# Values' key tiles in other column tiles, and the maxima's addition from VectorE to GpSimd

**Trace summary.** One profiled execution on the slowest core, in us unless ns is written; L12 is line 12 of the kernel. 1 busy time (PEld: TensorE's weight loads), 2 busy tenths in 40 slices (PEclk: granted clock), 3 DMA queues, 4 the chain that ended last, 5 costly groups with the idle time before them and its releaser, 6 DMA issues.

```text
span 316.2 us, 9340 instructions; the slowest of 8 cores (309.6 to 316.2 us)
## 1 busy us (share of the span) xinstructions
PE 295.7 (94%) x3868; PEld 214.6 (68%) x3868; DVE 227.4 (72%) x611; ACT 179.9 (57%) x260; POOL 106.6 (34%) x89
## 2 busy tenths in 40 slices
PE   8499789999997959999989999999999999999995
PEld 8177668887876747785356676676667666766674
DVE  0539798955667524475479998989899898877763
ACT  1322438054031435824158878888898888888860
POOL 0001469397386894630020080304012040302140
PEclk9879899999999997999999999999999999999999
DMA  6999982199302484997922343334323432341001
GB/s 134 238 245 268 222 276 87 15 312 287 120 1 100 136 253 72 192 284 179 264 52 74 82 103 97 67 94 104 98 67 93 104 94 67 98 102 52 4 2 66
DMA packets 28777, 41.13 MB, mean 130 GB/s; under 512 B 7600, under 2 KB 18608, under 8 KB 28096
## 3 DMA queue, kind: packets, MB, share of 16 engines
q1 hardware_dynamic: 28736, 40.54, 49.5%
HBM read 32.83 MB, written 7.70 MB: 128 GB/s over the span
## 4 chain that ended last, share of the span: by engine, by line
PE 58%; DVE 3%; issue 2%; POOL 0%; DVEq 0%
PE ps L839 13%; PE ps L816 13%; PE ps L854 13%; PE ps L730 6%; PE ps L954 3%; PE ps L939 2%; PE ps L1041 2%; PE ps L799 2%; PE ps L790 1%; PE ps L843 1%; DVE arena L1526 1%; PE ps L882 1%; PE ps L754 1%; PE ps L821 1%; DVE qstack L1685 0%
## 5 line engine op out<-in xcount | busy, mean ns | idle before, releaser
L1526 DVE TENSOR_REDUCE arena<-ps 128x1 f32<-128x512 f32 x160 | 104.9, 686 | 21.3 <-PE ps L821 17.6
L1253 ACT ACTIVATE arena<-ps 128x1024 f32<-128x1024 f32 (+1 forms) x96 | 88.1, 919 | 15.4 <-PE ps L839 11.7
L816 PE MATMUL ps<-kstack,qstack 127*32 127x512 bf16 x640 | 73.8, 385 | 0.6 <-DVE arena L1526 0.4
L854 PE MATMUL ps<-arena,vall 128*17 128x256 f32 (+3 forms) x1024 | 63.2, 305 | 0.0
L839 PE MATMUL ps<-qstack,kstack 128*32 128x256 bf16 (+4 forms) x896 | 52.6, 253 | 0.5 <-ACT qstack L1228 0.5
L839 PEld LDWEIGHTS ps<-qstack,kstack 128*32 128x32 bf16 (+1 forms) x896 | 38.2, 97 | 12.9 <-ACT arena L1253 6.4
L854 PEld LDWEIGHTS ps<-arena,vall 128*17 128x17 f32 x1024 | 36.0, 96 | 5.9 <-issue 0.2
L493 POOL TENSOR_SCALAR maskq<-arena 128x256 bf16<-128x256 f32 x7 | 7.5, 1068 | 92.9 <-DVE arena L1519 92.9
L816 PEld LDWEIGHTS ps<-kstack,qstack 127*32 127x32 bf16 x640 | 24.2, 94 | 21.4 <-DVE arena L1526 17.9
L1141 ACT CAST arena<-arena 128x1024 bf16<-128x1024 f32 (+1 forms) x10 | 9.6, 961 | 39.4 <-POOL arena L1711 39.4
L730 PE MATMUL ps<-wh,xh 128*128 128x512 f32 x64 | 26.9, 421 | 2.7 <-POOL wl L1693 1.8
(11 more groups left out here) (183 smaller groups left out, 514.2 us busy)
## 6 DMA issues: line engine op xcount, KB each, us to landing
k_parts<-arena SPq DMA_DIRECT2D x16, 384.0 KB, 6.4
kstack<-k_parts SPq DMA_DIRECT2D x32, 192.0 KB, 3.4
kstack<-k_parts SPq DMA_DIRECT2D x32, 128.0 KB, 3.2
qstack<-x SPq DMA_DIRECT2D x3, 1024.0 KB, 13.7
arena<-rope SPq DMA_DIRECT2D x4, 512.0 KB, 15.6
qstack<-xt SPq DMA_DIRECT2D x2, 1024.0 KB, 12.9
kstack<-k_parts SPq DMA_DIRECT2D x32, 64.0 KB, 3.2
qstack<-q_parts SPq DMA_DIRECT2D x12, 128.0 KB, 4.6
```

What stands on the lines that cost most here:

```text
L816: mm = pe.matmul(o, qstack[0:P - 1, h, q0:q0 + 32], kstack[0:P - 1, h % RING, key:key + BW], start=True, stop=(r > 0), tile_position=(0, at))
L854: mm = pe.matmul(PV[32 * r:32 * r + VW, q0:q1], v4[:, h, j, :], prob[:, i % PROBS, at:at + q1 - q0], start=(j in PV_FIRST), stop=(j in PV_ ...
L1253: nc.scalar.activation(prob[:, i % PROBS, 0:WIDTH[g]], s2_pair(i)[:, 0:WIDTH[g]], ACT.Exp, scale=float(HD) ** -0.5).then_inc(exp_done, 1)
L1526: nc.vector.tensor_reduce(mxp[:, h % 2, n:n + 1], S1[i % 2], AX.X, ALU.max).then_inc(s1_read, 1)
```

**Starting point.**

| what | value |
|---|---|
| median of the runs shown | 316.13 us |
| profiled execution | 318.11 us |
| its span, slowest core (7) | 316.2 us |
| spans of the other cores | 309.6 to 313.7 us |
| PE busy | 295.7 us, 94% |
| DVE busy | 227.4 us, 72% |
| ACT busy | 179.9 us, 57% |
| POOL busy | 106.6 us, 34% |

**Reference program.**

```python
q, k = rope(q), rope(k)
gate = einsum('bshd,bnhd->bhsn', q, mean of k over chunks of 64)
gate = where(future, NEG, gate); gate = where(own chunk, -NEG, gate)
allowed = (chunk of the key is in top 4 of gate) & causal
p = softmax(where(allowed, (q . k) / sqrt(D), NEG))
o = p @ v
o = o * rsqrt(mean(o * o) + EPS) * o_norm_weight * sigmoid(g)
x + o @ Wo.T + experts(xn)
```

**Patch.** Four things:

- `QUAD`: tile 8 moves from quadrant 3 to 0, 11 from 3 to 2, 12 from 2 to 1, 13 and 14 from 0 to 3, 15 from 1 to 3. `PV_LAST`, the last product of each quadrant, follows. The order of the matmuls stays.
- `maxima_own` moves from VectorE to GpSimd, same operands. It waits for the head's last piece to be reduced and for the maxima of the head before; VectorE's first piece of a head waits for the sum that read its buffer.
- GpSimd's program becomes a loop over heads, which begins each with the sum of the next head. The residual sum is done in head 2, a gating two heads after its merge, the masks of a batch in heads 4, 8, ..., 24.
- The output weights are split by quarters in heads 5 to 8, and TensorE's output waits for four steps.

```diff
-QUAD = {1: 0, 2: 1, 3: 2, 4: 3, 5: 0, 0: 1, 9: 2, 6: 1, 7: 2, 10: 3, 8: 3, 11: 3, 12: 2, 13: 0, 14: 0, 15: 1}
+QUAD = {1: 0, 2: 1, 3: 2, 4: 3, 5: 0, 0: 1, 9: 2, 6: 1, 7: 2, 10: 3, 8: 0, 11: 2, 12: 1, 13: 3, 14: 3, 15: 3}
-PV_LAST = {14, 15, 12, 11}
+PV_LAST = {8, 11, 12, 15}
...
-                    pe.wait_ge(wo_split, 1)
+                    pe.wait_ge(wo_split, KT)
...
             def piece(h, n):
                 i = s1_at(h, n)
+                if n == 0 and h >= 2:
+                    dve.wait_ge(mx_step, h - 1)
                 dve.wait_ge(s1_done, i + 1)
...
-            def maxima_own(h):
-                dve.wait_ge(s1_read, s1_at(h, NP_ - 1) + 1)
-                nc.vector.tensor_tensor(mxs, mxp[:, h % 2, :].unsqueeze(1).broadcast_to((P, QT, NP_)), pick_sb[:],
-                                        ALU.add).then_inc(mx_step, 1)
...
-                if h + 1 < NH:
-                    maxima_own(h + 1)
...
-            pool.wait_ge(ld_res, 16)
-            pool.wait_ge(e_read, QT)
-            nc.gpsimd.tensor_tensor(xres, xres, esum, ALU.add).then_inc(res_ready, 1)
...
-            for bt in range(2, NHB):
-                masked(nc.gpsimd, pool, bt)
-                if bt >= 3:
-                    gated(bt - 3)
-                if bt == 2:
-                    pool.wait_ge(ld_b, 16 * 4)
-                    pool.wait_ge(v_done, ST)
-                    nc.gpsimd.tensor_copy(woh, wo_sb).then_inc(wo_high, 1)
-                    pool.wait_ge(wo_high, 1)
-                    nc.gpsimd.tensor_tensor(wol, wo_sb, woh.bitcast(F32), ALU.subtract).then_inc(wo_split, 1)
...
-            for bt in range(NHB - 3, NHB - 1):
-                gated(bt)
+            def maxima_own(h):
+                pool.wait_ge(s1_read, s1_at(h, NP_ - 1) + 1)
+                wait(pool, mx_ready, h)
+                nc.gpsimd.tensor_tensor(mxs, mxp[:, h % 2, :].unsqueeze(1).broadcast_to((P, QT, NP_)), pick_sb[:],
+                                        ALU.add).then_inc(mx_step, 1)
+
+            def output_weights(k):
+                if k == 0:
+                    pool.wait_ge(ld_b, 16 * 4)
+                    pool.wait_ge(v_done, ST)
+                nc.gpsimd.tensor_copy(woh[:, k, :], wo_sb[:, k, :]).then_inc(wo_high, 1)
+                pool.wait_ge(wo_high, k + 1)
+                nc.gpsimd.tensor_tensor(wol[:, k, :], wo_sb[:, k, :], woh[:, k, :].bitcast(F32), ALU.subtract).then_inc(wo_split, 1)
+
+            maxima_own(0)
+            for h in range(NH):
+                if h + 1 < NH:
+                    maxima_own(h + 1)
+                if h == 2:
+                    pool.wait_ge(ld_res, 16)
+                    pool.wait_ge(e_read, QT)
+                    nc.gpsimd.tensor_tensor(xres, xres, esum, ALU.add).then_inc(res_ready, 1)
+                bt = (h + 7) // HB
+                if h >= 2 and merge_after(h - 2) is not None:
+                    gated(merge_after(h - 2))
+                if h in range(HB + 1, HB + 1 + KT):
+                    output_weights(h - HB - 1)
+                if (h + 7) % HB == HB - 1 and 2 <= bt < NHB:
+                    masked(nc.gpsimd, pool, bt)
```

More of the change, by code:

```diff
@@ L1562, in _ @@
                 piece(0, n)
-            maxima_own(0)
             piece(1, 0)
```

**Forecast.** ScalarE was taken to end F to Z, and the last quadrant to empty to end Z to F. Gains of 1.33 + 0.37 + 0.54 = 2.2 us took 316.13 to 313.9, range 312.4 to 315.5.

**After the run.** The kernel now needs 0.83% less time.

The kernel after the change takes 314.24 us (median of 15 runs, 312.56 to 344.12), beside 316.13 for the kernel before (15 runs, 315.21 to 320.51). The ratio is 0.9917, 95% interval 0.9892 to 0.9941: 2.6 us less, between 1.9 and 3.4. The highest times of any kernel here are executions with one die slower than the other, and the ratios leave them out. The forecast was 313.9, in 312.4 to 315.5.

The account below looks back on a forecast made before the run.

Parts of the forecast that it names:

- F and Z: F: first full-width weight load of a head's scores; Z: next head's first narrow one; F to Z 2.46, Z to F 1.92 us.
- Rival 2: Long waits are hidden anyway: head 0's gain is waited for again a head later; 315.2 to 316.1 us, chance 0.11.
- Head 0, forecast 1.33: VectorE's long sum beside GpSimd's residual sum goes away in head 0, F to F falling from 5.91; gain 1.33 us.
- Head 5, forecast 0.37: VectorE's sum, long beside GpSimd's cast, goes away: F to F from 4.75 to 4.38; gain 0.37 us.
- The tiles, forecast 0.54: Values' tiles in other quadrants, Z to F: F 0.02 us earlier as quadrant 2 stays last; 0.018 x 30 heads = 0.54 us.
- rival 3: Slower through matmul order: tiles 13, 14, 15 can't be sent while quadrant 2 is behind; 317.1 us, chance 0.06.
- the decisive point of 206.69: Tile 13's first pass in the last group of a head: a start later than 206.69 would speak for rival 3.
- The sum on GpSimd, forecast 0.25 long with 1.5 of room: The moved pick sum takes 0.25 us on GpSimd, with 1.5 us of room before VectorE's maxima need it; cost 0.
- nobody waits for it: Expected sign of being right: the sum on GpSimd takes 0.1 to 0.6 us and no engine waits for it.
- GpSimd in head 8, forecast about 5.0 us and 0.4 of room: GpSimd's worst head: gating, a quarter of the weights and masks take about 5.0 us; next sum has 0.4 room, cost 0.
- VectorE "0.05 earlier" than ScalarE: End of F to Z: ScalarE's mask-row copy is the bound, VectorE's release with its piece's matmuls is 0.05 us earlier.

Follow-up runs that it names:

- e2: The changed kernel with the old QUAD and PV_LAST, so GpSimd's part alone: loop 139.37 us against 141.04 before and 138.63 after; one run 315.58 us.
- e3: The kernel before with GpSimd's residual sum done late, behind the last batch's masks; pick sum stays on VectorE: loop 139.72 us against 141.04, one run 319.51 us.
- e9: e8 with the pick sum back on VectorE, GpSimd's program otherwise unchanged: loop 136.48 us against 135.06; one run 312.16 us beside 318.26 for the kernel before.
- e1: The kernel before with the new QUAD and PV_LAST, so the tiles alone: loop 140.35 us against 141.04; one run 315.06 us.
- e4: The changed kernel with tile 11 in quadrant 3 and 13 in 2: loop 137.72 us against 138.63; 313.84 us, ratio to the kernel before 0.9901.
- e8: e4 with ScalarE's mask-row copy of two heads split into one per head: loop 135.06 us against 137.72; ratio to the kernel before 0.9801, on another chip 0.9854.
- e5: The changed kernel with an unused 128x512 addition ahead of GpSimd's sum from head 2 on: loop 140.43 us against 138.63; one run 320.18 us.
- e7: The changed kernel with the exponential of full-width scores cut from 1024 to 768 columns: loop 133.87 us against 138.63; one run 313.53 us.
- e6: The changed kernel with an unused 128x1024 addition ahead of GpSimd's sum from head 2 on: loop 153.89 us against 138.63; one run 335.74 us.

**Why the prediction came out, point by point.**

**F and Z as the two measuring points.** They held: F to Z was 2.47 before and after, and in the ordinary heads the tiles acted only between Z and F, as the sum had assumed. Rival 2 falls by the same measure: what head 0 gained stayed gained, heads 1 to 4 keep their time to 0.02, and none of the first eight is newly long.

**Head 0, forecast 1.33: measured 1.35.** e2 gives 1.32 of it (5.94 to 4.62). The mechanism, VectorE standing still for a GpSimd instruction, is shown by e3 (the neighbour gone, 0.16) and by e9 (another neighbour, 1.80). The Trainium skill (GPSIMD Engine Reference, Specifications) has contention with GpSimd for VectorE instructions with two SBUF inputs. These rows agree, and show how long it lasts here: until GpSimd's instruction has ended. The reductions, which read PSUM, were not lengthened. Before, one of them started 0.14 after the residual sum of the earlier trace rows and took its usual 0.69 (VectorE before):

```profile
160.50 0.69 DVE L1526 TENSOR_REDUCE arena<-ps 128x1 f32<-128x512 f32 x1 [1.22 <-PE ps L821]
```

VectorE after the change, head 0 and head 10; the maxima now follow the reductions with no sum between:

```profile
157.88 1.29 DVE L1530 TENSOR_REDUCE arena<-ps 128x1 f32<-128x512 f32 x2 [1.29 <-PE ps L822]
159.08 0.16 DVE L1537 TENSOR_REDUCE maskq<-arena 128x2 bf16<-128x10 f32 x1
...
201.67 1.41 DVE L1530 TENSOR_REDUCE arena<-ps 128x1 f32<-128x512 f32 x2 [0.28 <-POOL arena L1767]
203.00 0.16 DVE L1537 TENSOR_REDUCE maskq<-arena 128x2 bf16<-128x10 f32 x1
203.85 1.29 DVE L1530 TENSOR_REDUCE arena<-ps 128x1 f32<-128x512 f32 x2 [0.32 <-PE ps L822]
```

**Head 5, forecast 0.37: measured 0.41.** GpSimd's part alone gives 0.38, and most of the rest is the tiles' 0.02.

**The tiles, forecast 0.54: measured 0.69.** Of the three terms this was the one furthest off. The 0.018 per head was right (head 9: 4.35 to 4.33), and 0.02 in each of the heads without an event makes about 0.56. What I had not seen are two heads: head 0 fell by 0.09 in e1, and head 27 from 4.42 to 4.35 (4.42 in e2, 4.35 in e1). Both gains lie between Z and F; why they are larger than elsewhere stays open. With head 5's 0.03 back in e1, it comes to 0.69.

**Tile 13's start (rival 3).** Before, Z was at 205.19, here at 200.60, so the decisive point of 206.69 is 202.10 here. The narrow window on the matmuls of the changed kernel:

```profile
201.94 0.23 PE L855 MATMUL ps<-arena,vall 128*17 128x64 f32 x1
...
202.15 0.42 PE L855 MATMUL ps<-arena,vall 128*17 128x128 f32 x7
```

Tile 13's first pass starts at 201.94, early, although tiles 11 and 12 ahead of it (128 columns, the first pass at 202.15) had not begun. Matmuls for a busy quadrant do not hold up those behind them here. Rival 3 falls, and e1, with a gain of 0.02 or more in nearly every head, says the same.

**The sum on GpSimd, forecast 0.25 long with 1.5 of room: 0.20 and 1.6.** ScalarE after the change has the same rows as in the earlier trace rows, 1.02 and 0.58:

```profile
198.86 1.02 ACT L1254 ACTIVATE arena<-ps 128x1024 f32<-128x1024 f32 x1 [0.36 <-PE ps L840]
199.91 0.58 ACT L1229 COPY qstack<-ps 32x512 bf16<-32x512 bf16 x1
```

One sentence on "nobody waits for it" was not quite so: the trace puts 0.28 us of VectorE's idle time at 201.67 down to this sum. That reduction starts 1.07 after Z, where before it started 1.01 after (205.39 + 1.50 - 0.69 = 206.20). The sum it waits for is one of a head before and long done. The 0.06 go with the added wait itself: this reduction starts 1.07 to 1.08 after Z in e2 and e4 too, 1.01 in e1 and e3, which lack the wait, and 1.13 in e8 against 1.06 in e9, which lacks it as well. It costs nothing: it ends at 202.36 (0.69 long), and the next one's matmuls end only about then (206.94 of the earlier trace rows is 202.35 by the distance of the two Z). One real wait is in head 29, where the maxima stood 0.3 us for the sum; the head kept its 4.55.

**GpSimd in head 8, forecast about 5.0 us and 0.4 of room: 5.2 and about 0.8.** GpSimd's timeline of the changed kernel, from the sum of one head to the sum of the next:

```profile
192.61 0.20 POOL L1767 TENSOR_TENSOR arena<-arena,pick_sb 128x10 f32<-128x10 f32 x1 [2.91 <-DVE arena L1530]
...
197.15 0.67 POOL L497 TENSOR_TENSOR maskq<-maskq,fut_sb 128x256 bf16<-128x256 bf16 x1
197.78 0.19 POOL L1767 TENSOR_TENSOR arena<-arena,pick_sb 128x10 f32<-128x10 f32 x1
```

From 192.61 to 197.78 is 5.17. Head 9 is not longer for it, and e5 showed that this is the first head that would be.

**Where a step was wrong: VectorE "0.05 earlier" than ScalarE.** e7 and e8 put it at 0.16. The reading came from head 9, and head 9 was not an ordinary head: the sum before it was one of the long ones (0.54 at 202.24), and it made VectorE late. In head 24 of the kernel before, with an ordinary sum, the piece's load comes 2.10 after F instead of 2.20:

```profile
272.81 0.10 PEld L816 LDWEIGHTS ps<-kstack,qstack 127*32 127x32 bf16 x4 [0.43 <-DVE arena L1526]
```

In e8 it comes 2.11 after F, and the first matmul of the scores follows it by 0.22:

```profile
205.03 0.28 PE L847 MATMUL ps<-qstack,kstack 128*32 128x256 bf16 x4
```

So the 0.21 of the piece's matmuls was right. Over the eight cores of the kernel before, the first matmul of the scores starts 0.29 after the piece's first in head 9, but 0.38 after it in most heads, where 0.23 is enough in e7 and e8: a lead of 0.06 in head 9 and 0.15 elsewhere. The forecast did not rest on the size of it, only on its sign. The next step would have: with 0.05 nobody would have split the copy, and it is worth 2.7 of the 3.6 us that e8 has over the changed kernel.

**What to carry to other kernels.**

Where a short two-input operation on VectorE is sometimes ten times as long as usual, as here, look at what GpSimd runs at that moment. If the two end together, it is a wait, and either of them can be moved, wherever it is cheapest. The operation's ordinary time is worth nothing if the next instruction waits for another engine anyway.

What counted for the column tiles was which of them is free last when the array is drained for a full-width load, not their sums over the loop. Count from the last point at which they were level.

A margin between two engines is to be read in a head without an event. Head 9 gave 0.05 where most heads have 0.15, and that hid a gain of 2.7 us.

Where the start of a loop varies by microseconds from core to core, compare the loop from its first to its last repeat. It agreed here within 0.1 us over the eight cores for the kernels before and after, and within about 0.2 in all others but e6, while the spans of the cores before lay up to 6.6 apart.

**What the runs showed of the hardware that I had not expected.**

The sum of 128x10 elements takes 0.204 us on GpSimd beside 0.16 on VectorE, 1.3 times as long. The Trainium skill (GPSIMD Engine Reference, Engine selection) has about twice for two inputs; at this size the measurement decides, and it is less.

The wait of VectorE lasted until GpSimd's instruction ended: 1.63 us of 2.36 where the sum began 0.75 after it, and 1.80 in e9, where it began 0.58 after it. So a 128x10 addition cost head 0 about 1.3 us before, and head 2 of e9 1.15.

TensorE started matmuls of column tiles out of the program's order: tile 13's at 201.94, while tiles 11 and 12, issued before it to busy quadrants, began from 202.15 on.
